# Attention and expert stack: the dense layers' first lead made in the last tiles of the first mixture, and another order of work in the last attention

### What is the reference?

```python
x = x + jnp.tanh(g_ffn[0]) * _L0_ffn_ref(_layernorm(x), ...)          # first mixture: top 2 of 8 experts
x = x + jnp.tanh(g_xattn[1]) * _L1_xattn_ref(_layernorm(x), ctx_2048, ...)
x = x + jnp.tanh(g_ffn[1]) * _L1_ffn_ref(x, ...)                      # dense layers
...
x = x + jnp.tanh(g_xattn[3]) * _L3_xattn_ref(_layernorm(x), ctx_2048, ...)

def _L1_xattn_ref(embeds, patch_embeds, patch_lens, W_in, b_in, g_res, g_init):
    h = rmsnorm(embeds, g_res)
    h = jnp.einsum('bld,ed->ble', h, W_in) + b_in
    h_patch = rmsnorm(patch_embeds, g_init)
    return _hnet_depool(h, h_patch, patch_lens)

def _L1_ffn_ref(x, w1_w, w1_s, w2_w, w2_s, h1_w, h1_s, h2_w, h2_s, w3_w, w3_s):
    h = jax.nn.silu(_tlin(x, w1_w, w1_s)) * _tlin(x, w2_w, w2_s)
    h = jax.nn.gelu(_tlin(h, h1_w, h1_s), approximate=False)
    h = jax.nn.gelu(_tlin(h, h2_w, h2_s), approximate=False)
    return _tlin(h, w3_w, w3_s)
```

### What does the change do?

In the first mixture, the lead of the dense layers' group 0 is made in pieces by a new class `Lead`, each engine's piece behind a given tile of the tiles 35 to 45. The partial sums of the first half stand one to four tiles earlier, so that the x of group 0 is complete. The two first weight pieces are loaded in tile 6. In the dense layers the lead of group 0 is gone; the other six weight pieces are split behind the steps 0, 1, 3, 5, 6 and 7 of group 0 in place of before it. The lead borrows the memory of `CTX`, which is loaded again (four transfers) during the dense layers. For the room of its two new tiles `MT` shares the memory of `SC` in the first attention, where a scan now waits for `dep_sum` in place of `dep_mix`. In the last attention TensorE's third scores group moves ahead of the last group of values, the fourth ahead of the transposes of the output; ScalarE's third exponential moves ahead of its gather; VectorE's sum moves behind the second maximum, and the addition of the shift out of it to ahead of the fourth.

```diff
-        self.EQ, self.SC, self.MT = (K.sb(st, n, [128, 512]) for n in ("EQ", "SC", "MT"))
+        self.EQ, self.SC = (K.sb(st, n, [128, 512]) for n in ("EQ", "SC"))
         self.CB = self.UU = self.EQ
+        self.MT = self.SC
...
-                dve.wait_ge(*sig("dep_mix")(g))
+                dve.wait_ge(*sig("dep_sum")(g))
...
+        self.lead = K.lead
+    def sum_of(self, t):
+        k = t - self.HALF - 5
+        return k if 0 <= k < 4 else k // 2 + 2 if 4 < k < 13 and k % 2 == 1 else None
+    def sp_next(self, t):
+        K = self.K
+        if t == 6:
+            for k in range(2):
+                K.sp_raw(self.raw2 + 3 + k, K.A["w1"][:, Mlp.PIECE * k:Mlp.PIECE * k + Mlp.PIECE], Mlp.PIECE)
+    def pool_lead(self, t):
+        if t == 37:
+            self.lead.pool_rsqrt(1, 0, True)
+        if t == 43:
+            self.lead.pool_rsqrt(2, 4, False)
+    def act_lead(self, i):
+        L = self.lead
+        if i == 37:
+            L.act_normal(1, 0)
+        if i == 38:
+            L.act_hi(1)
+        if i == 43:
+            L.act_normal(2, 4)
+        if i == 44:
+            L.act_hi(2)
+    def pe_lead(self, i):
+        L = self.lead
+        if i in (38, 44):
+            L.pe_turn(1 if i == 38 else 2)
+        if i == 40:
+            L.pe_win()
+    def dve_lead(self, i):
+        L = self.lead
+        if i == 35:
+            L.dve_stats(1, 0)
+        if i == 39:
+            L.dve_lo(1)
+        if i == 41:
+            L.dve_residual()
+        if i == 45:
+            L.dve_lo(2)
...
+class Lead:
+    def __init__(self, K, st):
+        self.K = K
+        flat = K.CTX[:, :, :].rearrange("p b d -> p (b d)")
+        self.XB, self.LP = (flat[:, 512 * i:512 * i + 512] for i in range(2))
+        self.XH, self.XL = (K.sb(st, f"LD{n}", [128, 512], F32R)[:, :] for n in "HL")
+        self.T = K.PS[5][:, :]
...
+    def dve_stats(self, n, slot):
+        K, dve, dv, st = self.K, self.K.nc.vector, self.K.dv, self.K.ST[:, slot, :]
+        for i in range(4):
+            dve.bn_stats(st[:, 8 + 6 * i:14 + 6 * i], K.X[:, i, :]).then_inc(*dv.up())
+        for i in range(4):
+            dve.wait_ge(dv.sem, dv.n - 3 + i)
+            ins = dve.bn_aggr(st[:, 2 * i:2 * i + 2], st[:, 8 + 6 * i:14 + 6 * i])
+        ins.then_inc(K.sig("l_stats").sem, 1)
...
+    def pool_rsqrt(self, n, slot, rms):
+        K, pool, po = self.K, self.K.nc.gpsimd, self.K.po
+        rs, mv = K.RS[:, slot, :], K.ST[:, slot, 0:8].rearrange("p (b c) -> p b c", c=2)
+        mul, add = (1.0 + LN_EPS, LN_EPS * LN_EPS) if rms else (1.0, LN_EPS)
+        pool.wait_ge(*K.sig("l_stats")(n))
+        pool.tensor_scalar(rs[:, 4:8], mv[:, :, 0], -1.0, 1.0, ALU.mult, ALU.mult).then_inc(*po.up())
+        pool.tensor_scalar(rs[:, 0:4], mv[:, :, 1], mul, add, ALU.mult, ALU.add).then_inc(*po.up())
+        pool.wait_ge(*po.now())
+        pool.tensor_tensor(rs[:, 0:4], rs[:, 0:4], K.HALF[:, 0:4], ALU.pow).then_inc(*po.up())
+        pool.wait_ge(*po.now())
+        pool.tensor_tensor(rs[:, 4:8], rs[:, 4:8], rs[:, 0:4], ALU.mult).then_inc(K.sig("l_rsqrt").sem, 1)
+    def act_normal(self, n, slot):
+        K, act, rs = self.K, self.K.nc.scalar, self.K.RS[:, slot, :]
+        act.wait_ge(*K.sig("l_rsqrt")(n))
+        if n == 2:
+            act.wait_ge(*K.sig("l_turned")(1))
+        for i in range(4):
+            ins = act.activation(self.XB[:, 128 * i:128 * i + 128], K.X[:, i, :], ACT.Identity,
+                                 scale=rs[:, i:i + 1], bias=rs[:, 4 + i:5 + i])
+        ins.then_inc(K.sig("l_xn").sem, 1)
+    def pe_turn(self, n):
+        K, pe = self.K, self.K.nc.tensor
+        if n == 2:
+            pe.wait_ge(*K.sig("l_read")(1))
+        pe.wait_ge(*K.sig("l_xn")(n))
+        K.turn4(pe, self.T, self.XB).then_inc(K.sig("l_turned").sem, 1)
+    def act_hi(self, n):
+        K, act = self.K, self.K.nc.scalar
+        act.wait_ge(*K.sig("l_turned")(n))
+        if n == 2:
+            act.wait_ge(*K.sig("l_win")(1))
+        act.copy(self.XH, self.T).then_inc(K.sig("l_hi").sem, 1)
+    def dve_lo(self, n):
+        K, dve = self.K, self.K.nc.vector
+        dve.wait_ge(*K.sig("l_hi")(n))
+        dve.tensor_tensor(self.XL, self.T, self.XH.bitcast(F32), ALU.subtract).then_inc(K.sig("l_lo").sem, 1)
+    def pe_win(self):
+        K, pe = self.K, self.K.nc.tensor
+        pe.wait_ge(*K.sig("l_lo")(1))
+        for i in range(4):
+            c = slice(128 * i, 128 * i + 128)
+            ins = K.three(pe, self.T[:, c], self.XH[:, c], self.XL[:, c], K.ws(1, "Win"), K.ws(0, "Win"))
+        ins.then_inc(K.sig("l_win").sem, 1)
+    def dve_residual(self):
+        K, dve, dv = self.K, self.K.nc.vector, self.K.dv
+        xs, dp = (t[:, 0:4, :].rearrange("p b d -> p (b d)") for t in (K.X, K.DEP))
+        dve.wait_ge(*K.sig("l_win")(1))
+        dve.tensor_tensor(self.LP, self.T, dp, ALU.add).then_inc(K.sig("l_read").sem, 1)
+        dve.wait_ge(*K.sig("l_read")(1))
+        dve.scalar_tensor_tensor(out=xs, in0=self.LP, scalar=K.TG[:, 1:2], in1=xs, op0=ALU.mult, op1=ALU.add).then_inc(*dv.up())
+        dve.wait_ge(*dv.now())
+        self.dve_stats(2, 4)
...
 class Mlp:
+    W1_AT = (0, 1, 3, 5, 6, 7)
...
     def sp(self):
-        for k in range(self.PIECES):
+        K, sp, sig = self.K, self.K.nc.sync, self.K.sig
+        for k in range(2, self.PIECES):
             a = self.PIECE * k
-            self.K.sp_raw(self.raw0 + k, self.K.A["w1"][:, a:a + self.PIECE], self.PIECE)
+            K.sp_raw(self.raw0 + k, K.A["w1"][:, a:a + self.PIECE], self.PIECE)
+        sp.wait_ge(*sig("m_h")(8))
+        for g in range(NGRP):
+            sp.dma_start(K.CTX[:, 4 * g:4 * g + 4, :], K.A["ctx"][:, 4 * g:4 * g + 4, :]).then_inc(sig("ctx_back").sem, 16)
...
     def pe(self):
-        self.pe_turn1(0)
-        self.pe_win(0)
-        self.pe_turn2(0)
         for g in range(NGRP):
             self.pe_mlp(g)
         self.pe_last_turn(NGRP - 1)
...
+        xh, xl = (K.XTh[:, c], K.XTl[:, c]) if g else (K.lead.XH, K.lead.XL)
+        if g >= 1:
+            pe.wait_ge(*sig("xt_lo")(2 * g))
         for r in range(8):
             u = 16 * g + r
             if u >= 4:
                 pe.wait_ge(*self.freed(u - 4))
             a = 128 * (r // 2) + 512 * (r % 2)
-            K.three(pe, self.bank(u), *self.pe_w1(a, 128), K.XTh[:, c], K.XTl[:, c]).then_inc(sig("m_h").sem, 1)
+            K.three(pe, self.bank(u), *self.pe_w1(a, 128), xh, xl).then_inc(sig("m_h").sem, 1)
...
     def act(self):
         K, sig, act, F = self.K, self.K.sig, self.K.nc.scalar, self.F
-        self.act_w1(0, 8)
-        F.act_hi(1, 0, self.lead_bank(0))
-        self.act_w1(8, 12)
-        F.act_hi(2, 0, self.lead_bank(0))
-        self.act_w1(12, 16)
+        self.act_w1(0, 4)
         for g in range(NGRP):
...
+                if g == 0 and a in self.W1_AT:
+                    n0 = 4 + 2 * self.W1_AT.index(a)
+                    self.act_w1(n0, n0 + 2)
...
+    def dve_next_w1(self, g, a):
+        if g == 0 and a in self.W1_AT:
+            n0 = 4 + 2 * self.W1_AT.index(a)
+            self.dve_w1(n0, n0 + 2)
     def dve(self):
         K, sig, dve, F = self.K, self.K.sig, self.K.nc.vector, self.F
         self.dve_w1(0, 4)
-        self.dve_stats1(0)
-        self.dve_w1(4, 7)
-        F.dve_normal(0, 1, 0)
-        self.dve_w1(7, 8)
-        F.dve_lo(1, 0, self.lead_bank(0))
-        self.dve_w1(8, 10)
-        self.dve_residual(0)
-        self.dve_w1(10, 12)
-        F.dve_normal(0, 2, 4)
-        F.dve_lo(2, 0, self.lead_bank(0))
-        self.dve_w1(12, 16)
         for g in range(NGRP):
             f = g + 1
             for k in range(4):
...
                 self.dve_low(12 * g + k, self.P[:, n % 2, :], self.HH[0][:, k, :, :])
+                self.dve_next_w1(g, k)
                 if f < NGRP:
...
                 self.dve_low(12 * g + a, self.S[:, (13 * g + a) % 4, :], self.HH[1 if a < 8 else 0][:, a % 4, :, :])
+                self.dve_next_w1(g, a)
...
     def pool(self):
         K, sig, pool = self.K, self.K.sig, self.K.nc.gpsimd
-        K.pool_rsqrt(1, 0, 4, rms=True)
-        K.pool_rsqrt(2, 4, 4)
...
     def pe_turns(self, s):
         K, sig, pe, A = self.K, self.K.sig, self.K.nc.tensor, self.K.PS[5][:, :]
+        if s % 4 == 0:
+            pe.wait_ge(*sig("ctx_back")(64))
...
+    def dve_shift(self, b):
+        K, dve = self.K, self.K.nc.vector
+        dve.tensor_tensor(K.X[:, b, :], K.X[:, b, :], K.GB[:, 1, :], ALU.add).then_inc(*K.dv.up())
     def dve_sum(self, b):
         K, sig, dve, dv, slot = self.K, self.K.sig, self.K.nc.vector, self.K.dv, (4, 8)[b % 2]
         if b >= 8:
             self.sums.dve(b)
-        dve.tensor_tensor(K.X[:, b, :], K.X[:, b, :], K.GB[:, 1, :], ALU.add).then_inc(*dv.up())
...
             values(8)
+            scores(2)
             values(12)
-            scores(2)
             if s < NBAT:
...
```

(128 more changed lines are left out.)

### Where does the old version spend its time?

How to read it: one execution, slowest core, us unless ns; L and a number is a source line. 1 busy time by engine, 2 the same in 40 slices (tenths; PEclk the granted TensorE clock), 3 DMA queues, 4 the chain that set the end, 5 groups by cost and what they waited for, 6 DMA issues and landing times.

```text
span 1113.4 us, 23577 instructions
## 1 busy us (share of the span) xinstructions
PE 916.6 (82%) x8435; PEld 731.5 (66%) x8435; DVE 665.5 (60%) x1745; ACT 435.2 (39%) x864; POOL 435.8 (39%) x718
## 2 busy tenths in 40 slices
PE   2867787999982989996898699988478887888898
PEld 2555665888861767775677488877256666777565
DVE  3888755876765555533567457555655667532565
ACT  0444535333322333231455255654224454553312
POOL 5444445444510545325666536462423352100100
PEclk9988967999995999997999599999558999976999
DMA  5311113111213000001232011221110010000352
GB/s 168 113 52 58 57 49 100 37 43 51 60 34 109 15 10 15 1 1 50 85 95 72 26 49 44 56 65 44 31 44 22 21 27 16 18 2 29 91 189 82
DMA packets 51310, 59.34 MB, mean 53 GB/s; under 512 B 7456, under 2 KB 36928, under 8 KB 50816
## 3 DMA queue, kind: packets, MB, share of 16 engines
q1 hardware_dynamic: 45776, 46.44, 13.7%
q0 software_dynamic: 4992, 10.23, 3.9%
q10 hardware_dynamic: 432, 1.18, 0.3%
HBM read 42.81 MB, written 9.24 MB: 47 GB/s over the span
## 4 chain that ended last, share of the span: by engine, by line
PE 63%; DVE 17%; issue 6%; DMA 5%; ACT 4%; POOL 3%; SPq 1%; another core or an unknown queue 0%; POOLq 0%; DVEq 0%; ACTq 0%
PE banks L412 9%; PE banks L420 5%; DVE NM L482 5%; PE bank L433 5%; PE bank L181 5%; PE banks L175 4%; PE banks L177 3%; PE banks L176 3%; PE banks L1813 3%; PE bank L2235 3%; PE bank L2126 2%; PE banks L1814 2%; PE banks L1816 2%; PE banks L1815 2%; PE bank L2063 2%
## 5 line engine op out<-in xcount | busy, mean ns | idle before, releaser
L412 PE MATMUL banks<-KT,QT 31*128 31x128 f32 (+1 forms) x1280 | 158.2, 380 | 76.5 <-DVE NM L482 35.4
L482 DVE TENSOR_REDUCE NM<-banks 128x4 f32<-128x1024 f32 (+1 forms) x112 | 136.8, 1222 | 117.3 <-PE banks L412 117.0
L412 PEld LDWEIGHTS banks<-KT,QT 31*128 31x128 f32 x1280 | 110.3, 218 | 112.7 <-issue 46.0
L456 ACT ACTIVATE EE<-banks 128x1024 f32<-128x1024 f32 x112 | 114.9, 1026 | 156.1 <-PE banks L420 155.7
L420 PE MATMUL banks<-QT,KT 32*128 32x128 f32 x1792 | 156.3, 317 | 2.6 <-ACT EE L456 2.5
L420 PEld LDWEIGHTS banks<-QT,KT 32*128 32x128 f32 x1792 | 129.4, 215 | 6.7 <-issue 5.4
L1745 POOL DMA_INDIRECT XG<-xn,SL x92 | 89.0, 967 | 108.5 <-PE bank L1783 88.1
L433 PE MATMUL bank<-EE,VV 128*32 128x128 f32 x1792 | 75.3, 315 | 0.9 <-ACT EE L456 0.8
L1882 ACT ACTIVATE ONE<-CP,EC 128x128 fp32r<-128x128 f32 x92 | 37.0, 402 | 80.0 <-PE bank L2065 46.1
L433 PEld LDWEIGHTS bank<-EE,VV 128*32 128x32 f32 x1792 | 54.3, 125 | 13.1 <-issue 8.2
L175 PE MATMUL banks<-HH,W1H 128*128 128x512 f32 x128 | 52.5, 410 | 6.0 <-DVE HH L2591 6.0
(11 more groups left out here) (405 smaller groups left out, 2393.2 us busy)
## 6 DMA issues: line engine op xcount, KB each, us to landing
RAW<-in_w SPq DMA_DIRECT2D x19, 512.0 KB
CBS<-cw SPq DMA_DIRECT2D x32, 256.0 KB, 3.5
ys<-Y SPq DMA_DIRECT2D x92, 64.0 KB
RAW<-in_w SPq DMA_DIRECT2D x8, 352.0 KB
KT<-in_keys SPq DMA_DIRECT2D x8, 256.0 KB, 2.9
KT<-KQ SPq DMA_DIRECT2D x32, 64.0 KB, 2.0
QT<-KQ SPq DMA_DIRECT2D x32, 64.0 KB, 2.1
CTX<-in_ctx SPq DMA_DIRECT2D x3, 512.0 KB, 4.2
```

What stands on the lines that cost most here:

```text
L412: ins = pe.matmul(out, self.QT[r, b1 % 4, 128 * g:128 * g + 128], moving(r, 128 * g), start=True, stop=True)
L456: act.activation(self.EE[:, b % 2, 2 * p:2 * p + 2, :].rearrange("p i k -> p (i k)"), self.K.SB[:, :], ACT.Exp).then_inc(sig("ee").sem, 1)
L482: dve.tensor_reduce(out, src, AX.X, ALU.max, negate=True).then_inc(sig("m1").sem, 1)
```

### How long did it take before?

| | |
|---|---|
| median of 3 runs | 1119.32 us (1117.18 to 1123.85) |
| profiled execution | 1114.71 us, span 1113.4 us |
| TensorE matmul busy | 916.6 us (82%) |
| VectorE busy | 665.5 us (60%) |
| ScalarE busy | 435.2 us (39%) |
| GpSimd busy | 435.8 us (39%) |
| chain that ended last | PE 63%, DVE 17%, issue 6%, DMA 5%, ACT 4%, POOL 3% |

### Did it help?

Change in run time: -2.9%.

The changed kernel takes 1085.32 us (median of 10 runs, 1081.44 to 1093.45), the kernel before beside it 1119.16 us (10 runs, 1112.26 to 1125.96). The ratio is 0.9709, with a 95% interval of 0.9672 to 0.9747: 33.8 us less.

A forecast was written before the change was run, and what follows sets the result against it. The prediction looked to TensorE's near-empty 26 us before the dense layers and its 22.6 us of waits in the last attention; 1119.3 - 18.5 (lead) - 5 (attention) = 1096 us, between 1084 and 1108.

The forecast's parts named there:

- the large term: Between the first mixture and the dense layers: moving the lead into the tiles removes some 23.5 us of 26 us.
- the second term: Last attention: of 22.6 us that TensorE waits on exponentials and maxima, the new order gains 5 us.
- The gap: From the mixture's last product to the layers' first matmul: 26 us shrink to about 2.5 us.
- The clock at the layers' start: Start of the dense layers, at granted clock 0.50: part of this goes with the shorter gap, 2 us gained.
- The tiles and group 0: Moved products and VectorE work in the first mixture's tiles lose 4 us; weight splitting in the layers' group 0 loses 3.
- The net of the lead: First mixture and dense layers: gains from gap and clock less losses in tiles and group 0, 18.5 us gained.
- The last attention: Values between third and fourth scores group, sum no longer ahead of the second maximum: 5 us of 22.6 us waits gained.
- The small terms: Reload of the context and shared tile of the first attention: cost nothing, as both have slack of whole steps.

### Why was the prediction right on the lead and short on the attention?

The forecast was 1096 us, faster with near certainty; the kernel takes 1085.3 us, 33.8 us less where 23 us were forecast. The direction and the large term were right. The step that failed is the size of the second term.

**The main cause of the outcome has two halves.** The first is the gap ahead of the dense layers, in which TensorE stood nearly empty: it went from 26.4 to 2.2 us. The second is the last attention, and there mostly TensorE's clock: with the last attention put back into its old order the kernel took 17.1 us less than the one before, so the early lead is worth 17.1 us (by the interval 11 to 22) and the new order 16 to 17 us (uncertain by some 7). When, in that old order, twelve transposes of a constant that nobody reads were added behind each fourth scores group, the kernel took 1089.8 us in place of 1108.6 us: 18.8 us less with more work and no instruction that an engine waits for moved. Within the noise that is as much as the new order gave.

**The gap.** The prediction said that TensorE's empty stretch between the mixture and the layers would shrink from 26 us to about 2.5 us, a gain of 23.5 us. By the two profiles it went from 26.4 to 2.2 us, 24.2 us. Right.

**The clock at the layers' start.** The prediction counted 2 us because part of the low clock would go with the gap. In some executions it did, in others not. In the profile of the changed kernel TensorE stood empty for 2.0 us there, the clock is 0.50 from 343 to 347 us and 0.63 from 345 to 350 us, and from the first matmul to the first one of the next layer it takes 8.2 us against 8.4 us before. In seven profiles of kernels with the same early lead TensorE stands empty for the same 2.0 us; behind it the clock is at 0.50 in five of them and at 1.00 in two, where that distance is 6.6 to 6.7 us. The dense layers as a whole take 145.1 us in those two and 146.0 to 146.3 us in the five, so the clock is worth about 1 us there. The Trainium skill, "TensorE: Matmul & The Clock Gate", "What's actually happening", says that the throttled clock is the default and that activity releases it; the trace agrees, in that the clock came back to 1.00 by 349 us with TensorE at work.

**The tiles and group 0.** The prediction took 4 us for the moved work in full tiles, and the mixture took 5.0 us longer after the change, 5 to 7 us in the other kernels that kept the lead. The size is near, but this is luck: the tiles 35 to 45, which hold the moved work, took 32.0 us in place of 32.9. The 5 us are lost between tile 25 and tile 28, where VectorE stands idle for 4.3 and 4.0 us (4.3 to 4.6 and 2.3 to 4.4 us in the seven kernels with the early lead); the kernel before has no such stretch there, but one of 2.6 us in tile 39, which is gone. The prediction had no term for that place. What VectorE waits for there the profile does not name. The gathers for the partial sums, which now come in four tiles one after the other just there, may be the reason, but no run moved them alone. For the weight splits in group 0 the prediction took 3 us; the dense layers as a whole took 1.7 us longer. The net of the lead, forecast at 18.5 us, is 24.2 - 5.0 - 1.7 = 17.5 us by the profile and 17.1 us by the timed runs, which cannot tell it from 18.5.

**The last attention.** The prediction took the 22.6 us that TensorE waits for exponentials and maxima as the pool to gain from, and counted 5 us of it. The profile shows 20.2 us less for the attention, the timed runs 16 to 17 us. That term was too small by a factor of three to four. Two things were wrong. The sum took a wait at its length only, while a wait between two scores groups also costs what the clock does afterwards: behind an empty stretch of 1.27 us in the tail (the stretch from the last maximum on) the clock fell to 0.50. With the old order and the early lead it stayed there for 30 us; in the kernel before it came back for some 3 us and fell again. The tail took 35.5 us before and 25.3 us after. And the waits themselves fell by more than 5 us within the steps (from the first maximum to the last): from the first transpose of an output to 3 us behind the last maximum, TensorE's waits of this kind went from 24.2 to 15.3 us.

**Which part of the change did it.** With TensorE's and ScalarE's new order alone (VectorE's put back) the tail took 25.3 us and the steps 190.2 us, as in the old order; the kernel took 12.4 us less than with the early lead alone. With VectorE's new order alone the steps took 183.1 us in place of 189.3 us and the tail, at 37.9 us, gained nothing; the kernel took 5.9 us less, which is not clear of the noise. TensorE's transposes of the output now stand behind the last scores group, and its empty stretch there is 0.68 us in place of 1.27 us; VectorE's sum no longer stands between the first and the second maximum. With both, no fall of the clock is left from the first transpose of an output on, and the steps take 178.7 us.

How the 10.6 us of the steps divide between clock and waits is not fully settled. Filling alone, which mends the clock and adds work, gave 3.2 to 3.5 us of them, while the same steps without filling scatter over 188.6 to 192.3 us; the other 7 us are by subtraction shorter waits, and no run isolates them. The tail's 10 to 11 us are the clock's: there the twelve unread transposes alone, in the tail only, gave 25.4 us in place of 36.4 us, and the kernel took 10.6 us less.

**The small terms.** That the reload of the context and the shared tile of the first attention cost nothing is not shown. From the end of the dense layers to the last attention, the one profile of the kernel before has 283.4 us, the changed kernel 287.7 us, and the other kernels with the reload 285.3 to 298.3 us: more in every one, with a scatter larger than the 4.3 us. No run isolates either.

**What was left.** The longest stretch at the low clock in the last attention is its start: from 788 to 840 us before and from 777 to 830 us after, the clock is 0.50 with TensorE busy for 77 to 79% of the time. Neither the change nor the added transposes, which start in the fifth step, touch it, and no run tried to.

**Range.** 1084 to 1108 us held the result near its lower edge. The granted clock in the page of before (5 in the twenty-ninth and thirtieth slice, where the attention starts, 7 and 6 at its tail) was the row that was not weighed.

### What carries over to other kernels?

Where short groups of matmuls wait for another engine, read the granted clock in slices of 1 or 2 us beside TensorE's busy time, and price a wait at its length plus the slow matmuls that may follow it. A cheap test is to put unread matmuls into the empty stretch: if the kernel gets faster with more work, and the clock reads 1.00 where it had fallen, the clock was the loss. Then look for real work to stand there, above all at the end of a pipeline, where the steps have less left to fill with, and remember that a busy share of 90% at half clock is about half the work: 75 instructions in 10 us of the tail at 0.50, 143 at 1.00, with nearly the same busy time.

### What did the runs show of the hardware that was not expected?

- Short empty stretches were enough. The clock fell to 0.50 behind stretches of 1.27 us (in the tail) and of 2.3 us (at 858 us), while behind waits of at most 0.9 us it stayed at 1.00 through the whole attention after its filling. It does not fall behind each longer one: behind 2.0 us at 871 us of the kernel before it stayed at 1.00, and around the same 2.0 us at the start of the dense layers it fell in five profiles of seven and held in two. In the tail the 1.27 us were enough in all four profiles that have them. The Trainium skill, "TensorE: Matmul & The Clock Gate", "A second HAM failure mode: psum-queue depth-cycling", tells of a kernel whose short idles between groups of matmuls make the clock swing between its two levels; the steps here agree with it.
- Once low, the clock stayed low under full work. In the run with the old order TensorE is busy for all 8 us from 978 to 986 us and the clock is 0.50 throughout; in the same tail at 1.00 it is busy for 6.82 of 8 us and the clock stays at 1.00:

```profile
978.00:986.00 8.00, 8.00 (x90) 6.68 (x82) 0.38 (x2) 3.16 (x6) 1.24 (x3) 0.50 0.01 3
```

```profile
966.00:974.00 8.00, 6.82 (x120) 5.43 (x113) 1.23 (x4) 4.67 (x9) 1.45 (x4) 1.00 0.01 3
```

  The first line is of the kernel with the early lead alone, the second of the kernel after. The same products thus held either level. Which one it was went with the empty stretches at the tail's start (1.27 us against 0.68 us); in the kernel before, the clock came back to 1.00 at 997 us and fell again from 1001 us, behind a second stretch of 1.22 us. The matmuls of the tail use 32 rows or 32 columns of the array; whether that keeps the clock from rising was not tried.
